# Attention stage of a two-layer kernel: scores on half of TensorE's rows, weighted sums in half bursts, and one merged stage behind the attention

## Chip, cores and metric

The kernel runs on one core of one Trainium2 chip. The metric is the device time of one execution in microseconds (us). The engines are TensorE (PE in the profile, its weight loads PEld), VectorE (DVE), ScalarE (ACT), GpSimd (POOL) and SyncE (SP), which starts most transfers.

## What is computed

A sequence of N = 4096 tokens with C = 256 features passes two layers, each `x = x + s * silu(ffn)`, with `s` an attention over the normalised rows. Layer 0 has a linear agent attention and an eight-expert network, layer 1 a causal softmax attention of 16 heads (head size 16, a linear distance bias) and a product-key lookup. What the change touches is the attention of layer 1:

```python
q = (x @ Wq + bq).reshape(Bb, Ss, H, HD)
k = (x @ Wk + bk).reshape(Bb, Ss, H, HD)
v = (x @ Wv + bv).reshape(Bb, Ss, H, HD)
scores = jnp.einsum('bthd,bshd->bhts', q, k) / jnp.sqrt(jnp.asarray(HD, x.dtype))
scores = scores + alibi[None]
scores = jnp.where(causal[None, None], -jnp.inf, scores)
attn = jax.nn.softmax(scores, axis=-1)
out = jnp.einsum('bhts,bshd->bthd', attn, v).reshape(Bb, Ss, Dd)
return out @ Wo + bo
```

and the preparation of the lookup: `q = gate @ wq.T`, `sim = einsum(q, keys)`, for which the kernel multiplies `wq` and `keys` once ahead of the loop over tokens.

## The kernel before, in words

`build` runs the stages one after another, each a block that all engines enter and leave together: layer 0 (normalise, transpose, route, experts, combine), then layer 1: normalise, transpose, `l1_values` (L764, projections), `l1_attention` (L874), `transpose_rows` of the attention's rows, `l1_output` (L1207, the product with Wo), `lookup_weights` (L1313), `lookup_experts` (L1348).

**The attention** works on 8 pairs of heads. The operands `ka` and `qa` of a pair are 128 partitions by 4096 columns in 16 bits: rows 0 to 53 belong to the first head, rows 64 to 117 to the second. A head's rows hold the high and low halves of the key or query and six special rows for the distance bias and the running maximum. There are two tiles `qa`, one for each head, each with zeros in the other head's rows, so every product of scores runs over all 128 rows of the array.

The queries come in 8 blocks of 512. For block b the work has two parts.

- **Chunks** (288 for a pair): `maxima_scores` (L1106) multiplies 128 queries with up to 512 keys into one of two banks `sq`; VectorE reduces the chunk to its row maxima (L1070). After the last chunk of a block `stage_maxima` (L1044) runs a chain of five to seven small VectorE operations, each waiting for the one before, that writes the block's maxima in two 16-bit halves into `stage`; `turn` (L1155) transposes it on TensorE, and ScalarE copies the rows into `qa` (`take_rows`, L1002).
- **Slots** (144 for a pair): `scores` (L1122) makes two products of 128 keys by 512 queries for one head into one of two double banks `st`; ScalarE takes the exponential of both at once (L999). Slots alternate between the two heads. Two slots, one of each head, are a **group**: `weighted` (L1139) adds its four products with the values, each on 32 columns of the array, into the bank `o4`, in one burst. The last group of a block has 256 queries instead of 512. A group on the diagonal gets the causal mask by an extra product with an identity (L1119 for chunks, L1135 for slots).

After a block, ScalarE copies `o4` to `o_sb` (`copy_block`, L1012), `pick` (L1162) brings its rows into token order by four products in 32 bits, and VectorE divides (`normalise`, L1075).

**The order of the work** is written out by hand: each engine executes `slot` for slot after slot, and chunk `AHEAD + 2 s` belongs to slot `s`, so that chunks are ahead of the slots that need their maxima. On TensorE (L1171) an even slot issues a chunk, two scores, a chunk; an odd slot two scores, two chunks and then the burst of the group before:

```python
                if n % 2 == 0:
                    maxima_scores(i, u, x, x + 1)
                scores(p, uu, n)
                ...
                maxima_scores(i, u, x + 1 - n % 2, x + 2)
                if n % 2 == 1:
                    if n >= 2:
                        weighted(p, uu, n - 3)
```

A chunk waits until VectorE has reduced the chunk two before it; a score waits for the exponential two slots before. The two kinds of wait stand in one in-order queue. A loop with four iterations covers two pairs of heads in each.

**Behind the attention** `transpose_rows` transposes all rows, `l1_output` starts by loading `wo`, `bo` and the two 4 MB lookup tables (L1232), multiplies, adds the bias and stores through two buffers `s_sb`; `lookup_weights` loads its own weights, waits for all of them, multiplies (L1336) and copies; only then does `lookup_experts` load its first rows (L1437) and start with `sims` (L1461).

Of the kernel before, what the change touches and what calls it, by code (L numbers as in the profile page):

```python
# [7 lines left out]
ALU = mybir.AluOpType  # L8
# [714 lines left out]
AHEAD = 2 * QT * NQ + 12  # L723
# [40 lines left out]
def l1_values(nc, mem, d, m):  # L764
# [15 lines left out]
    with nc.Block() as block:  # L780
# [20 lines left out]
        @block.gpsimd  # L801
        def _(pool):

            parts = [(m.vall[:, :, :, HD:HD + 1], 1.0), (m.stage[:, :, :], 0.0), (m.identb[:, :], 0.0),
                     (m.after[:, :], 0.0), (m.before[:, :], 0.0)]
            for u in range(2):
                parts += [(m.vpair[u][:, :, :, HD:], 0.0), (m.ka[u][:, :], 0.0),
                          (m.qa[u][0][:, :], 0.0), (m.qa[u][1][:, :], 0.0)]
# [4 lines left out]
            for mask, op, fill, base, step in ((m.identb, ALU.not_equal, 1.0, 0, -1), (m.after, ALU.is_ge, MASKED, 0, -1),  # L813
                                               (m.before, ALU.is_ge, MASKED, P - QB, 1)):
                nc.gpsimd.affine_select(out=mask[:, :], in_=mask[:, :], compare_op=op, fill=fill, base=base,
                                        pattern=[[step, mask.shape[1]]], channel_multiplier=-step).then_inc(added, 1)
# [57 lines left out]
def l1_attention(nc, mem, d, m):  # L874
# [11 lines left out]
    o_sb = t.sb("o_sb", [P, QB])  # L886
    mxc = t.sb("mxc", [P, 2, QT, NQ])
# [22 lines left out]
    c_pick = Count(mem, "block_picked", NQ)  # L910
# [4 lines left out]
    chunks = [(b, hd, a, k) for b in range(NQ) for hd in range(2) for a in range(QT) for k in range(b + 1)]  # L915
# [9 lines left out]
    def turn_slot(b, nxt):  # L925
        return (chunks_end[b] + nxt * CHUNKS - AHEAD + 1) // 2 + 1

# [16 lines left out]
    COPY, PICK = 1, 6  # L944
# [7 lines left out]
    with nc.Block() as block:  # L952
        @block.sync
        def _(sp):
            def load(p, u, source):
                sp.wait_ge(c_pv.sem, c_pv.at(p, -GROUPS))
                ka, qa = m.ka[u], m.qa[u]
                for hd in range(2):
                    r0 = hd * ROWS
                    h = bass.ds(2 * source + hd, 1)  # L960
                    for which, dst, order in ((0, ka, (0, 1, 0)), (1, qa[hd], (0, 0, 1))):
# [4 lines left out]
                    sp.dma_start(qa[hd][r0 + SPEC:r0 + LO, :], d["qspec"]).then_inc(c_load[u].sem, 16)  # L966
# [23 lines left out]
        def _(act):  # L990
# [11 lines left out]
            def take_rows(p, u, b):  # L1002

                act.wait_ge(c_turn.sem, c_turn.at(p, b + 1))
                for hd in range(2):
                    r = hd * ROWS + SPEC
                    last = nc.scalar.copy(
                        m.qa[u][hd][r:r + NSPEC, b * QB:(b + 1) * QB].rearrange("p (a q) -> p a q", a=QT),
# [21 lines left out]
            for b in range(NQ):  # L1030
                if chunks_end[b] <= AHEAD:
                    take_rows(0, 0, b)
            for s in range(LEAD):
                slot(0, 0, s, began=False)
            with act.Fori(0, PAIRS // 2) as i:
# [5 lines left out]
        def _(vec):  # L1041
            ch = Chain(vec, chain)

            def stage_maxima(p, b):  # L1044

                vec.wait_ge(c_max.sem, c_max.at(p, chunks_end[b]))
                ch.link(nc.vector.tensor_reduce(mx[:, :, :], mxc[:, :, :, 0:b + 1], AXX, ALU.max))
                for hd in range(2):
                    last = nc.vector.tensor_scalar(mx[:, hd, :], mx[:, hd, :], -1.0 / MSCALE,
                                                   m.start[:, bass.ds(2 * p + hd, 1), b], ALU.mult, ALU.add)  # L1050
                ch.link(last)
                vec.wait_ge(c_turn.sem, c_turn.at(p, b))
                if b == 0:
                    for hd in range(2):
                        last = nc.vector.tensor_copy(
                            m.stage[:, :, hd * ROWS + SPEC + 2:hd * ROWS + SPEC + 4],
# [865 lines left out]
```

## Time and profile before

| what | us |
|---|---|
| three runs, median (lowest to highest) | 4601.21 (4598.13 to 4601.38) |
| the profiled execution's own time | 4596.0 |
| its span, first to last instruction | 4594.2 |
| attention, slots running | 803 to 2705 of the span |
| last attention work to the lookup's first product | 2705 to 2799 |

The profile is of one execution; its own time is 1.8 us above its span and 5.2 us below the median of the three runs. In a timeline row the first column is the start, the second the time from the first start to the last end of the merged instructions. Matmuls are pipelined: a product of 512 columns is shown with 0.38 us, but the next can start 0.22 us after it.

### The profile page before, as it was taken

Reading aid. Unit: us, or ns where it says so; the run is one execution under the profiler, and the core shown is the slowest. Engines: PE = TensorE matmul, PEld = TensorE weight load, DVE = VectorE, ACT = ScalarE, POOL = GpSimd, SP = SyncE. Lnnn points to the kernel's source line nnn. Section 1 sums busy time; section 2 is a strip of 40 time slices with the busy share of each in tenths; the row PEclk is TensorE's granted clock in tenths of the full one; section 3 lists DMA queues with packets and bytes.
Section 4 is the critical chain, followed back from the end, with each engine's and each line's share of the span. In section 5 each row is a group of like instructions: output and inputs, shape, how many; then the busy total and the mean of one; then the engine's idle time right before and its main releaser. Section 6 shows DMA issues by size and latency. Waiting matters only on the chain. (4 is left out here: it accounts for less than half of the span.)

```text
span 4594.2 us, 89967 instructions
## 1 busy us (share of the span) xinstructions
PE 3929.9 (86%) x31231; PEld 2469.0 (54%) x31231; DVE 3414.3 (74%) x11060; ACT 2010.6 (44%) x2321; POOL 120.2 (3%) x142
## 2 busy tenths in 40 slices
PE   5899366999989998999899984788888888888888
PEld 4788242333333333333333343677777777777778
DVE  4122455878777777877787855999999999989995
ACT  2011121676757676766566641233333333333332
POOL 1100220000000000000000000000000000000000
PEclk8899686999999999999999996888888888888889
DMA  2588623001010101010101021000000000000000
GB/s 107 208 291 294 202 78 77 1 1 17 1 17 1 17 1 17 1 17 1 17 1 17 1 100 60 9 13 14 13 13 11 11 11 11 11 11 15 12 12 11
DMA packets 95357, 197.87 MB, mean 43 GB/s; under 512 B 16192, under 2 KB 75880, under 8 KB 81768
## 3 DMA queue, kind: packets, MB, share of 16 engines
q1 hardware_dynamic: 84448, 168.40, 11.9%
q0 software_dynamic: 4608, 12.59, 0.8%
q10 hardware_dynamic: 6048, 13.63, 0.8%
q8 instruction: 143, 2.34, 0.2%
q14 instruction: 110, 0.90, 0.1%
HBM read 154.74 MB, written 39.85 MB: 42 GB/s over the span
## 5 line engine op out<-in xcount | busy, mean ns | idle before, releaser
L1070 DVE TENSOR_REDUCE mxc<-sq 128x1 f32<-128x512 f32 (+2 forms) x2394 | 1440.9, 642 | 402.7 <-PE sq L1116 320.6
L999 ACT ACTIVATE pT<-st,abias_pair 128x1024 f32<-128x1024 f32 (+1 forms) x1159 | 1178.9, 1063 | 594.9 <-PE st L1131 459.8
L1116 PE MATMUL sq<-ka,qa 128*128 128x512 f16 (+2 forms) x2394 | 869.7, 374 | 99.5 <-DVE mxc L1070 33.2
L1116 PEld LDWEIGHTS sq<-ka,qa 128*128 128x128 f16 x2394 | 232.3, 97 | 932.4 <-DVE mxc L1070 811.2
L1131 PE MATMUL st<-qa,ka 128*128 128x512 f16 (+1 forms) x2318 | 679.6, 369 | 29.0 <-issue 29.0
L1151 PE MATMUL o<-pT,vpair 128*32 128x512 f32 (+1 forms) x4624 | 594.4, 583 | 0.0
L1529 PE MATMUL ps_up<-arena,G 128*128 128x256 f32 x2048 | 530.4, 428 | 25.1 <-DVE G L1697 25.1
L1529 PEld LDWEIGHTS ps_up<-arena,G 128*128 128x128 f32 x2048 | 444.5, 219 | 101.5 <-DVE G L1697 28.5
L1488 PE MATMUL ps_down<-xh_t,arena 128*128 128x128 f32 x4096 | 471.5, 277 | 5.5 <-ACT G L1552 5.5
L1488 PEld LDWEIGHTS ps_down<-xh_t,arena 128*128 128x128 f32 x4096 | 465.4, 193 | 13.0 <-ACT G L1552 11.5
L1577 ACT ACT_TABLE_LOAD x32 | 41.1, 1283 | 699.2 <-PE ps_up L1529 699.1
L1131 PEld LDWEIGHTS st<-qa,ka 128*128 128x128 f16 x2318 | 223.6, 101 | 172.0 <-issue 30.4
L1711 DVE TENSOR_TENSOR A<-rowX,iota 128x4096 f16<-128x4096 f16 x128 | 284.5, 2284 | 0.0
L1476 PE MATMUL ps_pick<-B,A 128*128 128x32 f16 x8192 | 241.0, 185 | 45.5 <-DVE G L1697 45.4
L1476 PEld LDWEIGHTS ps_pick<-B,A 128*128 128x128 f16 x8192 | 231.3, 102 | 54.0 <-DVE G L1697 52.1
L1552 ACT ACTIVATE G<-ps_down 128x512 f32<-128x512 f32 x256 | 150.2, 597 | 243.7 <-PE ps_down L1488 243.2
L1697 DVE TENSOR_TENSOR G<-ps_pick,G 128x512 f32<-128x512 f32 x256 | 173.2, 686 | 48.3 <-PE ps_pick L1476 47.5
L612 ACT ACTIVATE h<-ps_h,tab 128x128 f32<-128x128 f32 x160 | 45.6, 368 | 304.4 <-PE ps_h L540 304.4
L1559 ACT COPY steps<-rise 128x4096 f16<-128x4096 f16 x32 | 115.3, 3605 | 127.9 <-DVE rise L1649 127.9
L1151 PEld LDWEIGHTS o<-pT,vpair 128*32 128x32 f32 x4624 | 92.0, 108 | 141.7 <-ACT pT L999 86.5
L540 PEld LDWEIGHTS ps_h<-xe,w 128*128 128x128 f32 x1280 | 150.5, 194 | 4.2 <-DVE xe L578 2.3
L540 PE MATMUL ps_h<-xe,w 128*128 128x128 f32 x1280 | 151.0, 277 | 1.6 <-DVE xe L578 1.6
(250 smaller groups left out, 4269.8 us busy)
## 6 DMA issues: line engine op xcount, KB each, us to landing
w<-in_w SPq DMA_DIRECT2D x80, 1024.0 KB
kq<-halves SPq DMA_DIRECT2D x8, 1024.0 KB, 3.9
ka<-kq SPq DMA_DIRECT2D x54, 128.0 KB
qa<-kq SPq DMA_DIRECT2D x54, 128.0 KB
sorted_x<-blank SPq DMA_DIRECT2D x5, 1024.0 KB, 9.0
xs<-sorted_x SPq DMA_DIRECT2D x40, 128.0 KB
sorted_y<-y ACTq DMA_DIRECT2D x40, 128.0 KB, 1.7
x_rows<-in_x SPq DMA_DIRECT2D x4, 1024.0 KB, 9.8
```

What stands on the lines that cost most here:

```text
L540: last = mm(ps_h[b % 2][:, f // 4, (f % 4) * P:(f % 4 + 1) * P], w1[b][:, c, f * P:(f + 1) * P], xe[b % 2][:, c, :], start=(c == 0), stop= ...
L999: nc.scalar.activation(pT[s % 4][:, :, q0:], st[:, s % 2, :, q0:], ACT.Exp, bias=abias[u][:, hd, kt:kt + 1]).then_inc(c_exp.sem, 1)
L1070: nc.vector.tensor_reduce(mxc[:, hd, a, k:k + 1], sq[:, n % 2, 0:w], AXX, ALU.max).then_inc(c_max.sem, 1)
L1116: last = mm(sq[:, n % 2, 0:w], m.qa[uu][hd][:, q:q + P], m.ka[uu][:, k * QB:k * QB + w], start=True, stop=(k < b))
L1131: last = mm(st[:, s % 2, j, q0:], m.ka[u][:, kt * P:(kt + 1) * P], m.qa[u][hd][:, b * QB + q0:(b + 1) * QB], start=True, stop=(r < 0))
L1151: last = mm(o4[r:r + 32, q0:], m.vpair[u][:, GK * g + j, hd, :], pT[(s + hd) % 4][:, j, q0:], start=(g == 0), stop=(g == GK * b + 1))
L1476: last = mm(ps_p[g % 2][:, j, :], A[:, k, :], B[:, half, k, :], start=(half == 0), stop=(half == 1))
L1488: last = mm(ps_h[g % 2][:, j, :], m.down[:, c, g * HB + j, :], xh[:, c, :], start=(c == 0), stop=(c == CC - 1))
L1529: last = mm(ps_o[:, 0:C], G[:, j, :], m.up[:, j, :], start=(j == 0), stop=(j == JJ - 1))
L1552: nc.scalar.activation(G[:, g * HB:(g + 1) * HB, :], ps_h[g % 2][:, :, :], ACT.Gelu).then_inc(c_g.sem, 1)
L1697: v.tensor_tensor(part, ps_p[g % 2][:, :, :].rearrange("p t j -> p j t"), part, ALU.mult).then_inc(c_w.sem, 1)
L1711: last = v.tensor_tensor(A[:, k:k + P // 4, :].rearrange("p t (g r) -> p t g r", r=RL), rowX[:, k:k + P // 4, :].unsqueeze(2).broadcast_to ...
```

## The change

Seven things are changed.

- There is one `qa` for both heads, and each product of scores, chunk or slot, uses the 54 rows of its head alone, so it sits on the upper or the lower half of the array. The mask is applied by two products of 64 rows in place of one of 128.
- Chunks are ordered in twos that alternate between the heads; with `AHEAD` 6 larger, both chunks of a slot are of the slot's own head.
- The burst of a group is cut in two: 256 queries in an odd slot, the other 256 in the even slot after it (the last group of a block stays in one piece).
- TensorE's order in every slot is: first score, chunk, half burst, second score, chunk.
- The operations of `stage_maxima` are spread over the four chunks after a block's end, with their waits moved to the next step; `turn` comes three slots later.
- `pick` runs in two halves in two slots, `o_sb` has two buffers, and the reciprocal and the division are placed in a later slot each.
- `transpose_rows`, `l1_output` and `lookup_weights` become one stage: transposes and products alternate by groups of four tiles, all loads are issued at its start, the stores have four buffers, the first lookup table is loaded early in the attention and the second when the last rows have been transposed; the lookup's third step waits for the tables.

```diff
-AHEAD = 2 * QT * NQ + 12
+AHEAD = 2 * QT * NQ + 18
...
-    o_sb = t.sb("o_sb", [P, QB])
-    mxc = t.sb("mxc", [P, 2, QT, NQ])
+    o_sb = [t.sb(f"o_sb{b}", [P, QB]) for b in range(2)]
+    mxc = [t.sb(f"mxc{b}", [P, 2, QT, NQ]) for b in range(2)]
...
-    chunks = [(b, hd, a, k) for b in range(NQ) for hd in range(2) for a in range(QT) for k in range(b + 1)]
+    blocks = [[(a, k) for a in range(QT) for k in range(b + 1)] for b in range(NQ)]
+    chunks = [(b, hd, a, k) for b in range(NQ) for x in range(0, len(blocks[b]), 2) for hd in (1, 0)
+              for a, k in blocks[b][x:x + 2]]
...
-        return (chunks_end[b] + nxt * CHUNKS - AHEAD + 1) // 2 + 1
+        return (chunks_end[b] + nxt * CHUNKS - AHEAD + 1) // 2 + TURN
...
-    COPY, PICK = 1, 6
+    COPY, PICK, TURN = 1, 4, 4
...
-                act.wait_ge(c_pick.sem, c_pick.at(p, b))
-                nc.scalar.copy(o_sb[:, :], o4[:, :]).then_inc(c_osb.sem, 1)
+                act.wait_ge(c_pick.sem, c_pick.at(p, b - 1))
+                nc.scalar.copy(o_sb[b % 2][:, :], o4[:, :]).then_inc(c_osb.sem, 1)
...
-                    if n + 1 == chunks_end[b]:
-                        stage_maxima(pp, b)
+                    since = n - chunks_end[b - 1] if b else n
+                    if since < 4 and (b or x >= CHUNKS):
+                        stage_maxima(pp if b else pp - 1, (b - 1) % NQ, since)
...
-                    last = mm(sq[:, n % 2, 0:w], m.qa[uu][hd][:, q:q + P], m.ka[uu][:, k * QB:k * QB + w],
+                    used, half = slice(hd * ROWS, hd * ROWS + LO + HD), slice(hd * ROWS, (hd + 1) * ROWS)
+                    last = mm(sq[:, n % 2, 0:w], m.qa[uu][used, q:q + P], m.ka[uu][used, k * QB:k * QB + w],
                               start=True, stop=(k < b))
                     if k == b:
-                        last = mm(sq[:, n % 2, a * P:w], m.identb[:, :], m.after[:, :], start=False, stop=True)
+                        for y in range(2):
+                            last = mm(sq[:, n % 2, a * P:w], m.below_one[half, y, :], m.from_masked[half, y, :],
+                                      start=False, stop=(y == 1))
...
+                split = g < GK * b + 1
+                if part and not split:
+                    return
+                lo, hi = (part * QB // 2, (part + 1) * QB // 2) if split else (q0, QB)
...
-                        last = mm(o4[r:r + 32, q0:], m.vpair[u][:, GK * g + j, hd, :], pT[(s + hd) % 4][:, j, q0:],
-                                  start=(g == 0), stop=(g == GK * b + 1))
+                        last = mm(o4[r:r + 32, lo:hi], m.vpair[u][:, GK * g + j, hd, :], pT[(s + hd) % 4][:, j, lo:hi],
+                                  start=(g == 0 and part == 0), stop=(g == GK * b + 1))
...
-                if n % 2 == 0:
-                    maxima_scores(i, u, x, x + 1)
-                scores(p, uu, n)
+                scores(p, uu, n, 0)
+                maxima_scores(i, u, x, x + 1)
+                s0 = n - 3 - (n % 2 == 0)
+                if s0 >= 0:
+                    weighted(p, uu, s0, int(n % 2 == 0))
+                elif began:
+                    weighted(p - 1, 1 - uu, s0 + SLOTS, int(n % 2 == 0))
+                scores(p, uu, n, 1)
                 turned_now = turn_at(n)
...
-                maxima_scores(i, u, x + 1 - n % 2, x + 2)
-                if n % 2 == 1:
-                    if n >= 2:
-                        weighted(p, uu, n - 3)
-                    elif began:
-                        weighted(p - 1, 1 - uu, n - 3 + SLOTS)
-                done = block_before(n, PICK)
-                if done and (began or not done[1]):
-                    pick(p - 1 if done[1] else p, done[0], c_rows.at(p, turns_until(n)))
+                maxima_scores(i, u, x + 1, x + 2)
+                for part in range(2):
+                    done = block_before(n, PICK + part)
+                    if done and (began or not done[1]):
+                        pick(p - 1 if done[1] else p, done[0], c_rows.at(p, turns_until(n)), part)
...
-    c = Memory(nc, sems)
-    attT = c.sb("attT", [P, CC, N])
-    transpose_rows(nc, mem, "att", m.ident, m.att, attT)
-    l1_output(nc, mem, d, m, attT)
...
+            turn(0)
+            pe.wait_ge(wo_in, 32)
+            for g in range(G):
+                if g + 1 < G:
+                    turn(g + 1)
+                project(g)
+            pe.wait_ge(keys_in, 32)
...
+                    last = nc.tensor.matmul(turned[:, c, half, k:k + KEYS], wq[:, g, c * P:(c + 1) * P],
+                                            keys[:, g, :], start=True, stop=True)
...
-    lookup_weights(nc, mem, d, m)
+    l1_output(nc, mem, d, m)
```

## Rows read from the trace of the kernel before

**Rows 1.** Page, part 1: busy us of each engine, share of the span, instructions.
```profile
PE 3929.9 (86%) x31231; PEld 2469.0 (54%) x31231; DVE 3414.3 (74%) x11060; ACT 2010.6 (44%) x2321; POOL 120.2 (3%) x142
```

**Rows 2.** Stretches: busy us of each engine (instructions), then PEclk, DMA share, GB/s.
```profile
745.00:803.00 58.00, 41.27 (x116) 10.41 (x117) 45.82 (x92) 3.46 (x6) 0.00 (x0) 0.50 0.14 20
803.00:2705.00 1902.00, 1784.95 (x11067) 629.71 (x11065) 1488.74 (x2787) 1283.06 (x1354) 9.09 (x14) 0.99 0.05 8
...
2765.00:2797.00 32.00, 13.92 (x64) 13.73 (x64) 2.45 (x2) 0.00 (x0) 0.00 (x0) 0.53 0.40 143
```

**Rows 3.** Groups of instructions by line, from 803 to 2705 us.
```profile
L1070 DVE TENSOR_REDUCE mxc<-sq 128x1 f32<-128x512 f32 (+3 forms) x2319 | 1398.1, 643 | 366.0 <-PE sq L1116 311.2 <-PE sq L1119 35.7
L999 ACT ACTIVATE pT<-st,abias_pair 128x1024 f32<-128x1024 f32 (+1 forms) x1158 | 1177.8, 1063 | 594.9 <-PE st L1131 459.8 <-PE st L1135 132.5
...
L1135 PE MATMUL st<-before,identb 128*128 128x128 bf16 (+1 forms) x520 | 121.4, 247 | 0.0
L1119 PE MATMUL sq<-after,identb 128*128 128x128 bf16 x515 | 113.3, 220 | 0.0
...
L1007 ACT COPY qa<-misc 6x512 f16<-6x512 f16 x130 | 75.0, 577 | 9.2 <-PE misc L1159 6.5
...
L1015 ACT COPY o_sb<-o 128x512 f32<-128x512 f32 x65 | 38.0, 585 | 13.2 <-PE misc L1167 13.2
```

**Rows 4.** Timeline of one group, all engines, 1666.3 to 1671.2 us.
```profile
1665.41 2.12 ACT L999 ACTIVATE pT<-st,abias_pair 128x1024 f32<-128x1024 f32 x2 [1.02 <-PE st L1131]
...
1666.56 1.07 PE L1151 MATMUL o<-pT,vpair 128*32 128x512 f32 x8
...
1667.56 0.39 PE L1116 MATMUL sq<-ka,qa 128*128 128x512 f16 x1
...
1667.79 0.59 PE L1131 MATMUL st<-qa,ka 128*128 128x512 f16 x2
1667.99 2.58 DVE L1070 TENSOR_REDUCE mxc<-sq 128x1 f32<-128x512 f32 x4 [0.77 <-PE sq L1116]
...
1668.43 0.60 PE L1131 MATMUL st<-qa,ka 128*128 128x512 f16 x2
1668.50 2.12 ACT L999 ACTIVATE pT<-st,abias_pair 128x1024 f32<-128x1024 f32 x2 [0.97 <-PE st L1131]
...
1668.87 0.91 PE L1116 MATMUL sq<-ka,qa 128*128 128x512 f16 x2
...
1669.70 1.07 PE L1151 MATMUL o<-pT,vpair 128*32 128x512 f32 x8
```

**Rows 5.** Timeline at the end of a loop iteration, 1272 to 1292 us.
```profile
1275.49 0.64 PE L1151 MATMUL o<-pT,vpair 128*32 128x256 f32 x8
...
1276.06 0.39 PE L1116 MATMUL sq<-ka,qa 128*128 128x512 f16 x1
...
1276.88 1.03 PE L1167 MATMUL misc<-pick,o_sb 128*128 128x34 f32 x8
...
1287.82 1.03 PE L1131 MATMUL st<-qa,ka 128*128 128x512 f16 x2 [9.91 <-issue]
```

**Rows 6.** Groups of the whole span: products in 32 bits on the full array.
```profile
L834 PE MATMUL ps_kq<-arena,wkq 128*128 128x512 f32 x128 | 55.1, 593 | 0.0
```

**Rows 7.** Timeline behind the attention, 2690 to 2900 us.
```profile
2706.64 7.18 PE L193 MATMUL att_ps<-ident,arena 128*128 128x128 f32 x64 [2.00 <-PEq L952]
...
2718.49 15.77 PE L1244 MATMUL ps_o<-wo,attT 128*128 128x256 f32 x64 [4.67 <-DMA bo<-in_bo]
...
2745.01 2.59 DVE L1255 TENSOR_TENSOR s_sb<-ps_o,bo 128x1024 f32<-128x1024 f32 x2 [16.39 <-DMA s<-s_sb]
...
2746.29 15.73 PE L1244 MATMUL ps_o<-wo,attT 128*128 128x256 f32 x64 [12.03 <-DVE s_sb L1255]
...
2780.66 13.92 PE L1336 MATMUL ps_wk<-keys,wq 128*128 128x64 f32 x64 [18.64 <-DMA iota<-in_iota]
...
2799.40 6.10 PE L1466 MATMUL ps_sims<-wk,xs_t 128*128 128x512 f32 x8 [4.82 <-DMA xs_t<-xgT]
```

More of the change, by code:

```diff
@@ L811, in _ @@
                 pool.wait_ge(added, k + 1)
[L813 to L816, printed above, removed]
+            for hd in range(2):
+                r = slice(hd * ROWS, (hd + 1) * ROWS)
+                for mask in (m.from_one, m.from_masked):
+                    nc.gpsimd.affine_select(out=mask[r, :, :], in_=mask[r, :, :], compare_op=ALU.is_ge, fill=0.0, base=0,
+                                            pattern=[[-ROWS, 2], [1, P]], channel_multiplier=-1).then_inc(added, 1)
+                for mask, w in ((m.below_one, P), (m.below_masked, QB)):
+                    nc.gpsimd.affine_select(out=mask[r, :, :], in_=mask[r, :, :], compare_op=ALU.is_ge, fill=0.0,
+                                            base=w - P - 1, pattern=[[ROWS, 2], [-1, w]],
+                                            channel_multiplier=1).then_inc(added, 1)
         @block.tensor
@@ L942, in picks_before @@
         return sum(first_slot[b] + PICK < s for b in range(NQ)) - 1
-    COPY, PICK = 1, 6
+    COPY, PICK, TURN = 1, 4, 4
+    early = [b for b in range(NQ) if turn_slot(b, 0) < 0]
     def block_before(s, lag):
@@ L960, in load @@
                     h = bass.ds(2 * source + hd, 1)
[L961 removed]
+                    for which, dst, order in ((0, ka, (0, 1, 0)), (1, qa, (0, 0, 1))):
                         for half, r in zip(order, (0, HD, LO)):
@@ L1029, in _ @@
             act.sem_inc(c_osb.sem, c_osb.credit)
-            for b in range(NQ):
-                if chunks_end[b] <= AHEAD:
-                    take_rows(0, 0, b)
+            for b in early:
+                take_rows(0, 0, b)
             for s in range(LEAD):
                 slot(0, 0, s, began=False)
+            act.dma_start(*m.down_load).then_inc(m.tables_in, 16)
             with act.Fori(0, PAIRS // 2) as i:
@@ L1042, in _ @@
             ch = Chain(vec, chain)
[L1044 to L1056, printed above, removed]
-                            m.slopes[:, bass.ds(2 * p + hd, 1), :].broadcast_to([P, QT, 2]))
-                    ch.link(last)
-                hi = m.stage[:, :, :].rearrange("p a (h r) -> p h a r", h=2)
-                ch.link(nc.vector.tensor_copy(hi[:, :, :, SPEC], mx[:, :, :]))
-                nc.vector.tensor_tensor(hi[:, :, :, SPEC + 1], mx[:, :, :], hi[:, :, :, SPEC],
-                                        ALU.subtract).then_inc(c_stage.sem, 1)
@@ L1139, in weighted @@
-            def weighted(p, u, s):
+                used, half = slice(hd * ROWS, hd * ROWS + LO + HD), slice(hd * ROWS, (hd + 1) * ROWS)
+                if j == 0:
+                    if g == 0 and hd == 0:
+                        pe.wait_ge(c_rows.sem, c_rows.at(p, b + 1))
+                    pe.wait_ge(c_exp.sem, c_exp.at(p, s - 1))
+                kt = GK * g + j
+                r = kt - QT * b
+                last = mm(st[:, s % 2, j, q0:], m.ka[u][used, kt * P:(kt + 1) * P],
+                          m.qa[u][used, b * QB + q0:(b + 1) * QB], start=True, stop=(r < 0))
@@ L1141, in weighted @@
+                if r >= 0:
+                    w = (r + 1) * P - q0
+                    for y in range(2):
+                        last = mm(st[:, s % 2, j, q0:q0 + w], m.from_one[half, y, :], m.below_masked[half, y, QB - w:],
+                                  start=False, stop=(y == 1))
+                if j == GK - 1:
+                    last.then_inc(c_st.sem, 1)
+            def weighted(p, u, s, part):
                 b, g, _ = slots[s]
                 q0 = QB // 2 if g == GK * b + 1 else 0
-                pe.wait_ge(c_exp.sem, c_exp.at(p, s + 2))
+                split = g < GK * b + 1
+                if part and not split:
+                    return
+                lo, hi = (part * QB // 2, (part + 1) * QB // 2) if split else (q0, QB)
+                if part == 0:
+                    pe.wait_ge(c_exp.sem, c_exp.at(p, s + 2))
@@ L1421, in stages, with run @@
         return i < NT, 1 <= i <= NT, 2 <= i <= NT + 1, i + 1 < NT, i >= 3
-    def run(eng, step):
-        for i in range(3):
+    def run(eng, step, first=0):
+        for i in range(first, 3):
             step(i, True)
@@ L1532, in _ @@
             sims(0)
-            run(pe, step)
+            for i in range(2):
+                step(i, True)
+            pe.wait_ge(m.tables_in, 32)
+            run(pe, step, 2)
         @block.scalar
```

240 lines of the change are left out of this document (150 added, 90 removed).

## The prediction

> **What bounds the kernel now.** I read the page first: TensorE is busy 86% of the span, VectorE 74%, ScalarE 44% [rows 1]. Shares over the whole span mix stages, so I cut it by stages. The attention's slots take 1902 us of it, with the granted clock at 0.99 of full speed, that is at 2.4 GHz; VectorE is busy 78% of that stretch, ScalarE 67%, and TensorE's 94% is a sum of pipelined lengths, not of its queue's time [rows 2]. Next I asked who waits. VectorE idles 366 us before its chunk reductions, nearly all for the product it reduces; ScalarE idles 595 us before its exponentials, all for scores [rows 3]. So both wait for TensorE, and the question is what TensorE does meanwhile. The timeline of one group answers it [rows 4]: from one burst to the next 3.14 us pass, 1.00 us of them from the burst's start to the next chunk. While the burst runs, neither a chunk nor a score comes out: VectorE then sits 0.77 us idle and ScalarE 0.97 us. The queue itself is not full: eight products of 512 columns at 0.22 us (1667.56 to 1667.79, the shown 0.39 is latency) are 1.72 us, and the burst costs 1.09 us (below), 2.81 of 3.14. The average over the 576 groups is 1902 / 576 = 3.30 us; the 0.16 us above the typical group (92 us in all) are loop ends, each with a stop of some 10 us that no wait explains [rows 5], three of them, and block ends. Behind the attention, 94 us pass to the lookup's first product, much of it waiting for loads and stores [rows 7].
>
> **The price of a burst.** A full burst takes 1.00 us to the next product, one of 256 queries 0.57 us (1275.49 to 1276.06) [rows 4, 5]. Streaming doubles from one to the other, so the fixed part is 0.14 us. Going in costs more: the last chunk before a burst starts at 1669.39 (0.91 less 0.39 after 1668.87), the burst at 1669.70, 0.31 us instead of 0.22, though the exponentials it needs had ended at 1667.53 [rows 4]. So a whole burst costs 1.09 us, a half burst 0.66 us, and cutting one in two adds 0.23 us to TensorE's queue. The Trainium skill (TensorEngine Tiling, Key Properties) speaks against this cut: changing the tiling mode drains the engine. The trace agrees, with the 0.09 us in and 0.14 us around that were just read; by the rule the array drains at every half burst, twice as often as now.
>
> **Do two halves run together?** This is the term that decides. In the new order every slot ends with a chunk on one half of the array, and the next slot begins with a score on the other; all else in a slot shares a half. If those two overlap, 0.22 us goes per slot. No row of before has a product on half the rows. The nearest rows are the four column strips of a burst: eight records of 512 columns in 32 bits finish in 1.00 us [rows 4], where on the full array one such record takes 55.1 / 128 = 0.43 us, eight 3.44 us [rows 6]. Strips of columns overlap nearly fully, so I take the halves of rows to overlap fully; the bounds are 0 and 0.22 us per slot. The Trainium skill (TensorE: Matmul & The Clock Gate, Part 3) says the same of row groups: products on different ones run concurrently, a few ns apart. No run here shows it yet.
>
> **A full group after.** TensorE's queue for two slots: eight products less two that overlap, 6 x 0.22 = 1.31 us, and two half bursts, 1.33 us: 2.63 us. VectorE needs four reductions, 2.58 us with the last one's full length, 2.5 us each time [rows 4]. ScalarE's ring is longer: from a slot's first score to its second lie a score, a chunk and a half burst, 0.22 + 0.22 + 0.66 = 1.10 us; the second score is shown with 0.38 us, the exponential starts 0.12 us after its end (1668.38 to 1668.50) and takes 1.06 to 1.11 us, and the score two slots later waits for it. That is 2.71 us without any time for the release, 2.83 us if that also takes 0.12 us; I take 2.76 us, as other waits in the row groups resolve faster. All three engines come close together, the ring last. Gain: 3.14 - 2.76 = 0.38 us for 512 full groups, **195 us**. For the 64 short groups I count nothing: their bursts stay whole.
>
> What the change adds to that:
>
> - Masks are doubled: 515 more products of 128 columns (0.055 us) and 520 of 128 or 256 (0.055 or 0.11 us) [rows 3], 28 + 43 = 71 us of queue. TensorE has some 0.13 us a group to spare behind the ring, and a chunk's mask may lie beside the other half's score; I take half, **35 us**, with 0 and 71 as bounds.
> - `take_rows` and `copy_block` are 113 us of ScalarE [rows 3]. Today they hide in its idle third. Afterwards ScalarE has only 0.63 us of 2.76 free, and what stands in front of an exponential lengthens the ring. I take **25 us**, bounds 0 and 50.
> - `pick` and `turn` use the whole array and now stand among products on half of it: 128 half picks and 64 turns, a drain each. I take the 0.09 us of a burst's entry, **17 us**; bounds 0 and 34 (both ways).
> - Taken away: the small VectorE chain no longer stands between two chunks, the turn comes when its input is long there, the copy of a block no longer waits for the pick (13.2 us [rows 3]), and a pick of 1.03 us no longer holds the queue in one piece [rows 5]. The block ends are about 40 of the 92 us above; I take **20 us**, bounds 0 and 40.
> - The loop's stops stay. The 4 MB table early in the attention meets DMA engines that are 5% busy [rows 2]: nothing; if the first heads' loads waited for it, some 10 us once. The GpSimd masks are made while the projections run: nothing.
>
> Attention: 195 - 35 - 25 - 17 + 20 = **138 us less**.
>
> **The merged stage.** Now 2705.2 to 2799.4, 94 us. After: entry 1.4 us; `bo` lands some 4 us after the entry, beside the first transposes; all transposes 7.2, products 15.8 + 15.7, the keys 13.9, a copy 1.2, and from there to the lookup's first product the 3.6 us of today: about 62 us. What goes are the waits: 16.39 us for a store held up by the tables, 12.03 us of TensorE behind it, 18.64 us for the lookup's own loads [rows 7]. The keys ran at a granted clock of 0.53 [rows 2]; coming straight behind dense products they may take 7 us instead of 14. So 32 to 41 us; I take **36**. The second table has some 20 us to land before the lookup's third step needs it, and is then alone on the queues.
>
> Ahead of the slots, six more chunks at 0.62 us, less some of the small chains: **2 us more**, at a clock of 0.50 in that stretch as now [rows 2].
>
> **Sum.** The profiled execution took 4596.0 us; 4596.0 - 138 - 36 + 2 = 4424 us. It stood 5.2 us below the median of the three runs, so on the runs' scale I say 4429 us. A measurement of this kernel can tell about 0.2%, 9 us, from no change.
>
> **Rivals.**
>
> - **The halves don't overlap; the change loses** (10%). Place: TensorE's queue at each of 1152 slot boundaries. A full group is then 8 x 0.22 + 2 x 0.66 = 3.05 us of queue, and nothing is left to hide the rest: 0.09 x 512 = 46 us won, against 71 of masks, 34 of drains and 25 of picks that now stand in a full queue: 84 us lost, 34 won behind the attention, 4646, so about 4650 us. For it: nothing of before shows the halves together. Against: the strips of columns do. It decides where the overlap stays under 50 / 1152 = 0.04 us of 0.22.
> - **Half of the overlap** (12%), say 0.1 us a boundary, since the score's wait or its weight load comes late: 2.85 us a group, 148 - 71 - 25 - 34 + 20 = 38 us, and 34 behind: about 4530 us.
> - **VectorE becomes the bound** (6%): the ring is shorter than I add up, and four reductions of 0.63 us set 2.52 us: 0.62 x 512 = 317, less masks and drains 52, and 34 behind: 4297, about 4300 us.
> - **The clock falls** (3%). In the stretch ahead of the slots the granted clock is 0.50 with TensorE busy 41 of 58 us [rows 2], so being busy for two thirds did not raise it there. If products on half the rows left the attention at 1.2 GHz, streaming doubles: 6 x 0.43 + 2 x 1.1 = 4.8 us a group, about 5450 us. Against: the new queue is denser than today's, which keeps 0.99.
>
> The forecast itself has 67%, and 2% go to no change within 0.2% (a weak overlap that just pays for its drains). Its own ends follow from the bounds: ring 2.71 with the mild terms, 220 + 20 + 39, gives 4320; ring 2.83 with the hard ones, 159 - 71 - 50 - 34, gives about 4565. The range leaves out VectorE as the bound and both slow cases: 4335 to 4565. Faster: 67 + 12 + 6, one less for the forecast's slow tail, 84%; same 4%; slower 12%.
>
> **What would show it.** Right: from half burst to half burst some 1.38 us, a chunk's and the next score's product starting within hundredths of a us of each other at each slot boundary, VectorE's idle time before its reductions from 366 to about 150 us, and ScalarE's release being the last wait at a slot's first score. The lookup's first product should come some 60 us after the attention. Wrong: a score that starts 0.22 us after the other half's chunk (no overlap); a half burst that costs over 0.7 us with its entry; a granted clock under 0.9 in the attention; stops at the loop's ends that grow with the longer instruction stream.

## The result, and the profile after

The kernel after takes 4550.5 us (median of four runs, 4535.3 to 4562.7) against 4599.7 us before on the same chip: a ratio of 0.9892 [0.9861, 0.9922], 49 us less where 172 were forecast. The profiled execution took 4562.7 us, the longest of the four and 12 us above their median, with a span of 4561.0 us. Two differences of the traces come first: from the last attention work to the lookup's first product 58 us instead of 94, and from the first exponential of the attention to the last 1880.9 us instead of 1885.4. So the merged stage gave what was expected of it, and the attention, forecast to lose 138 us, lost 5 in this execution.

The page's part 1 after (busy us, share, instructions), against [rows 1]:

```profile
PE 3997.5 (88%) x36407; PEld 2542.9 (56%) x36407; DVE 3367.5 (74%) x10997; ACT 2056.2 (45%) x2322; POOL 103.3 (2%) x142
```

Stretches of the kernel after, with the columns of [rows 2]; the last two rows are the stretch ahead of the end of the loop's first iteration, and that end:

```profile
745.00:803.00 58.00, 44.59 (x149) 14.49 (x149) 44.01 (x90) 3.46 (x6) 0.00 (x0) 0.50 0.22 30
803.00:2705.00 1902.00, 1847.04 (x16220) 699.86 (x16220) 1445.65 (x2730) 1328.93 (x1355) 9.08 (x14) 0.95 0.06 10
...
1260.00:1284.00 24.00, 23.82 (x232) 9.73 (x228) 18.55 (x35) 16.42 (x19) 1.29 (x2) 1.00 0.31 45
1284.00:1312.00 28.00, 18.66 (x99) 7.30 (x98) 8.26 (x16) 6.80 (x8) 0.00 (x0) 0.51 0.24 30
```

The attention's granted clock is 0.95 where it was 0.99. It isn't evenly lower: there are stretches at 1.2 GHz (0.50), as the last row shows: TensorE, busy 23.82 of the 24 us ahead, is busy 18.66 of 28 there, around the stop that ends the iteration. Added up from the trace's record of the clock, without the stretch in which the attention begins, they are 174 us in 20 stretches, before 37.5 us in 4. Groups of lines, 803 to 2705 us, against [rows 3]:

```profile
L1083 DVE TENSOR_REDUCE mxc<-sq 128x1 f32<-128x512 f32 (+3 forms) x2325 | 1413.0, 643 | 452.7 <-PE sq L1139 300.8 <-PE sq L1143 139.8
L1006 ACT ACTIVATE pT<-st,abias_pair 128x1024 f32<-128x1024 f32 (+1 forms) x1159 | 1228.3, 1066 | 563.8 <-PE st L1157 367.1 <-PE st L1162 181.9
L1139 PE MATMUL sq<-ka,qa 54*128 54x512 f16 (+3 forms) x2324 | 745.1, 375 | 26.0 <-DVE mxc L1083 17.7
```

VectorE was to idle some 150 us before its reductions, in place of 366; it idles 453, still for products. The timeline of a typical group says why (all engines; L1139 chunk, L1157 score, L1184 half burst, L1083 reduction, L1006 exponential):

```profile
1680.93 0.64 PE L1184 MATMUL o<-pT,vpair 128*32 128x256 f32 x8
...
1681.50 0.39 PE L1157 MATMUL st<-qa,ka 54*128 54x512 f16 x2
...
1681.73 0.52 PE L1139 MATMUL sq<-ka,qa 54*128 54x512 f16 x2
1681.86 0.09 PEld L1139 LDWEIGHTS sq<-ka,qa 54*128 54x128 f16 x1 [0.25 <-DVE mxc L1083]
1682.00 2.28 ACT L1006 ACTIVATE pT<-st,abias_pair 128x1024 f32<-128x1024 f32 x2 [0.59 <-PE st L1157]
1682.14 2.54 DVE L1083 TENSOR_REDUCE mxc<-sq 128x1 f32<-128x512 f32 x4 [0.34 <-PE sq L1139]
...
1682.18 0.64 PE L1184 MATMUL o<-pT,vpair 128*32 128x256 f32 x8
...
1682.75 0.39 PE L1157 MATMUL st<-qa,ka 54*128 54x512 f16 x1
...
1682.97 0.38 PE L1139 MATMUL sq<-ka,qa 54*128 54x512 f16 x1
1683.17 0.09 PEld L1157 LDWEIGHTS st<-qa,ka 54*128 54x128 f16 x1 [0.19 <-ACT pT L1006]
1683.17 0.39 PE L1157 MATMUL st<-qa,ka 54*128 54x512 f16 x1
1683.48 0.09 PEld L1139 LDWEIGHTS sq<-ka,qa 54*128 54x128 f16 x1 [0.22 <-DVE mxc L1083]
1683.49 0.39 PE L1139 MATMUL sq<-ka,qa 54*128 54x512 f16 x1
...
1683.80 0.64 PE L1184 MATMUL o<-pT,vpair 128*32 128x256 f32 x8
...
1684.38 0.39 PE L1157 MATMUL st<-qa,ka 54*128 54x512 f16 x2
...
1684.60 0.52 PE L1139 MATMUL sq<-ka,qa 54*128 54x512 f16 x2
```

From burst to second burst (1680.93 to 1683.80) pass 2.87 us; before, 3.14 [rows 4]; forecast, 2.76. Read it as a ring: the chunk at 1681.73 is reduced from 1682.14, the one at 1681.86 behind it; when this second reduction is done, the chunk that waited for its bank starts, at 1683.49; 0.31 us behind it the half burst, 0.58 behind that the score, and 0.22 behind the score, on the same half of the array, the chunk that corresponds to the first one, at 1684.60. While burst and score pass, no chunk can run, and VectorE waits 0.34 us.

Behind the attention (TensorE's timeline, against [rows 7]):

```profile
2738.94 7.07 PE L1383 MATMUL ps_o<-wo,attT 128*128 128x256 f32 x32
2745.85 7.25 PE L1399 MATMUL att_turned<-keys,wq 128*128 128x64 f32 x64
2761.27 4.64 PE L1552 MATMUL ps_sims<-wk,xs_t 128*128 128x512 f32 x5 [8.17 <-DMA xs_t<-xgT]
```

The keys take 7.25 us, before 13.92; the waits for the store and for the lookup's loads are gone. What is left ahead of the lookup's first product is the wait for its first rows, 8.17 us (before, 4.82).

### The profile page after: what moved, and what is told of

It is laid out like the page before. It is cut to its first block and busy times, and to the rows that moved or that the text cites. A ratio compares the mean times of both kernels' runs of the same rounds, so it can differ in the third digit from the quotient of the medians.

```text
span 4561.0 us, 100196 instructions
## 1 busy us (share of the span) xinstructions
PE 3997.5 (88%) x36407; PEld 2542.9 (56%) x36407; DVE 3367.5 (74%) x10997; ACT 2056.2 (45%) x2322; POOL 103.3 (2%) x142
## 5 line engine op out<-in xcount | busy, mean ns | idle before, releaser
L1083 DVE TENSOR_REDUCE mxc<-sq 128x1 f32<-128x512 f32 (+2 forms) x2400 | 1456.0, 641 | 485.9 <-PE sq L1139 306.6
L1006 ACT ACTIVATE pT<-st,abias_pair 128x1024 f32<-128x1024 f32 (+1 forms) x1159 | 1228.3, 1066 | 563.8 <-PE st L1157 367.1
L1139 PE MATMUL sq<-ka,qa 54*128 54x512 f16 (+2 forms) x2400 | 783.1, 380 | 60.4 <-DVE mxc L1083 25.6
L1157 PE MATMUL st<-qa,ka 54*128 54x512 f16 (+1 forms) x2318 | 713.5, 385 | 26.6 <-issue 22.1
L1184 PE MATMUL o<-pT,vpair 128*32 128x256 f32 x8728 | 724.4, 405 | 0.0
L1157 PEld LDWEIGHTS st<-qa,ka 54*128 54x128 f16 x2318 | 184.6, 93 | 569.6 <-issue 498.8
L1139 PEld LDWEIGHTS sq<-ka,qa 54*128 54x128 f16 x2400 | 221.2, 95 | 268.1 <-DVE mxc L1083 202.9
L1184 PEld LDWEIGHTS o<-pT,vpair 128*32 128x32 f32 x8728 | 174.3, 109 | 284.7 <-issue 250.9
L1162 PE MATMUL st<-below_masked,from_one 64*128 64x256 bf16 (+1 forms) x1040 | 157.4, 255 | 0.0
L1143 PE MATMUL sq<-from_masked,below_one 64*128 64x128 bf16 x1092 | 155.1, 225 | 0.0
```

The costliest lines, as they stand in the source:

```text
L1006: nc.scalar.activation(pT[s % 4][:, :, q0:], st[:, s % 2, :, q0:], ACT.Exp, bias=abias[u][:, hd, kt:kt + 1]).then_inc(c_exp.sem, 1)
L1083: nc.vector.tensor_reduce(mxc[b % 2][:, hd, a, k:k + 1], sq[:, n % 2, 0:w], AXX, ALU.max).then_inc(c_max.sem, 1)
L1139: last = mm(sq[:, n % 2, 0:w], m.qa[uu][used, q:q + P], m.ka[uu][used, k * QB:k * QB + w], start=True, stop=(k < b))
L1143: last = mm(sq[:, n % 2, a * P:w], m.below_one[half, y, :], m.from_masked[half, y, :], start=False, stop=(y == 1))
L1157: last = mm(st[:, s % 2, j, q0:], m.ka[u][used, kt * P:(kt + 1) * P], m.qa[u][used, b * QB + q0:(b + 1) * QB], start=True, stop=(r < 0))
L1162: last = mm(st[:, s % 2, j, q0:q0 + w], m.from_one[half, y, :], m.below_masked[half, y, QB - w:], start=False, stop=(y == 1))
```

## Experiments

Each kernel was timed against the kernel before on its own chip (4593.5 to 4598.1 us there). The group is the commonest interval between two exponentials of one head in blocks 4 to 7; the attention is its first to its last exponential; the last column is the time at 1.2 GHz within it, without the stretch in which it begins.

| kernel | us | ratio [95%] | group | attention | 1.2 GHz |
|---|---|---|---|---|---|
| before | 4599.7 | | 3.14 | 1885 | 38 |
| after | 4550.5 | 0.9892 [0.9861, 0.9922] | 2.87 | 1881 | 174 |
| e1, merged stage alone | 4556.2 | 0.9911 [0.9894, 0.9928] | 3.14 | 1882 | 34 |
| e2, 128 rows | 4543.4 | 0.9888 [0.9872, 0.9905] | 3.08 | 1868 | 41 |
| e3, whole bursts | 4728.8 | 1.0303 [1.0269, 1.0336] | 3.30 | 2035 | 113 |
| e4, picks in one piece | 4505.1 | 0.9799 [0.9782, 0.9815] | 2.87 | 1836 | 85 |
| e5, heads swapped | 4392.2 | 0.9558 [0.9542, 0.9574] | 2.69 | 1712 | 58 |
| e6, operation beside reductions | 4546.8 | 0.9881 [0.9862, 0.9899] | 2.89 | 1879 | 150 |
| e7, early scores twice | 4569.8 | 0.9937 [0.9920, 0.9953] | 2.87 | 1893 | 126 |
| e8, e4 and e5 | 4381.4 | 0.9532 [0.9516, 0.9548] | 2.69 | 1704 | 51 |
| e9, reductions delayed | 4725.1 | 1.0300 [1.0277, 1.0323] | 3.15 | 2036 | 246 |
| e10, e2 and e5 | 4541.3 | 0.9884 [0.9868, 0.9901] | 3.08 | 1868 | 38 |
| e11, e8 with early full rows | 4479.2 | 0.9747 [0.9730, 0.9763] | 2.69 | 1804 | 82 |
| e12, e9 and e5 | 4523.9 | 0.9836 [0.9819, 0.9852] | 3.00 | 1849 | 85 |

**e1: the merged stage alone.** The attention and the projections of before, with the stages behind them merged and the first table loaded early, by one line ahead of the attention's loop:

```diff
+            act.dma_start(*m.down_load).then_inc(m.tables_in, 16)
             with act.Fori(0, PAIRS // 2) as i:
```

> The attention of before, with the merged stage and the early tables alone. Theory A (the merged stage gives 36 us by taking waits away, the attention of the change gives almost nothing on balance): 4600 - 36 = 4564 us, the attention's 144 slots of a pair at 231.6 us in the median as before. Rival (the stage's gain comes from the attention leaving the clock and the queues in another state, or the early table delays the first pairs): less than 20 us won, 4580 or more.

Measured 4556.2: 40 us less than before. From the last attention work on, its rows are those of the kernel after:

```profile
2747.48 7.25 PE L1361 MATMUL att_turned<-keys,wq 128*128 128x64 f32 x64
2762.84 5.90 PE L1514 MATMUL ps_sims<-wk,xs_t 128*128 128x512 f32 x8 [8.11 <-DMA xs_t<-xgT]
```

So 40 of the change's 49 us come from here. All that it does to the attention nets some 9 us in the medians, and the two intervals overlap.

**e2: 128 rows instead of 54.** Two `qa` tiles with zeros and single masks as before, all else as after.

```diff
-                    last = mm(sq[:, n % 2, 0:w], m.qa[uu][used, q:q + P], m.ka[uu][used, k * QB:k * QB + w],
+                    last = mm(sq[:, n % 2, 0:w], m.qa[uu][hd][:, q:q + P], m.ka[uu][:, k * QB:k * QB + w],
```

> The changed kernel with products of scores on all 128 rows again (two tiles qa, one mask product), all else changed. Theory A (halves that overlap shorten the queue, but the chunk banks, the extra tile switches at picks and turns and a lower granted clock in the short blocks give nearly all of it back): TensorE's queue sets the pace at 1.72 + 1.33 = 3.05 us a full group, no stretch of the attention below 2.4 GHz beyond the few of before, picks and turns without extra switches: about 228 us a pair against 231.6 before and 235 changed, so about 4535 us, no slower than the changed kernel. Rival B (the overlap of the halves is what the change gains, at the full 0.25 us a group): 3.15 us or more a group and about 4620 us.

Measured 4543.4, level with the kernel after (the intervals overlap): half rows, the centre of the change, bring nothing in the form they have there. The group is 3.08 us, about the 3.05 of a full queue (1.72 for eight products, 1.33 for two half bursts); half rows shorten it to 2.87. Adding each block's best time over the eight pairs gives 227.8 us here and 223.9 after, so half rows win 31 us there. What the blocks take above their best is 48 us here and 92 after, 44 lost again; nearly all of the 92 lie in blocks with a stretch at 1.2 GHz.

**e3: whole bursts.** The burst stays in one piece in the odd slots.

```diff
-                split = g < GK * b + 1
+                split = False
```

> The changed kernel with whole bursts in odd slots, as before, and all else changed. Theory A (with the halves overlapping, a group lasts as long as the ring of the two chunk banks around a burst: 0.31 into the burst, 1.00 of burst, 0.22 for a score, 0.42 for the chunk to come out, then the reductions): about 3.2 us a full group instead of 2.9, so some 100 us more than the changed kernel, 4650 us. Rival C (the doubled drains of the half bursts are what ate the gain): faster than the changed kernel, 4500 us or less.

Measured 4728.8, 178 us more than after, where A said about 100; its group came near (3.30 for 3.2). Cutting the burst is worth more than its drains cost. The idea that doubled drains ate the gain has fallen.

**e4: picks in one piece.** All four picks of a block stand in slot PICK + 1.

```diff
-                for a in range(part * QT // 2, (part + 1) * QT // 2):
+                for a in range(QT):
...
-                for part in range(2):
+                for part in range(1, 2):
```

> The changed kernel with each block's four picks in one piece in the later of the two slots. Theory A (every visit to the full array costs an entry of 0.09 and an exit of about 0.1 us and keeps the halves of two slots apart): one visit less per block, about 0.5 us for 64 blocks, 30 us less than the changed kernel, 4520 us. Rival D (what counts is how long TensorE withholds chunks in one piece; half picks spare VectorE): no gain or a loss, 4550 to 4570 us.

Measured 4505.1, 45 us less than after, more than A's 30. In the kernel after, the group with the two half picks takes 4.40 us in blocks 3 to 6, 2.2 a slot and 1.53 more than a typical group; the pick's group before takes 3.64 to 3.70 in blocks 3, 5 and 6, some 0.5 more than its typical 3.14. TensorE's timeline of the kernel after shows both (L1202 pick):

```profile
1762.30 0.38 PE L1139 MATMUL sq<-ka,qa 54*128 54x512 f16 x1
1762.81 0.60 PE L1202 MATMUL misc<-pick,o_sb 128*128 128x34 f32 x4
1763.34 0.39 PE L1157 MATMUL st<-qa,ka 54*128 54x512 f16 x1
...
1764.67 0.38 PE L1139 MATMUL sq<-ka,qa 54*128 54x512 f16 x1
1764.98 0.63 PE L1202 MATMUL misc<-pick,o_sb 128*128 128x34 f32 x4
1765.55 0.39 PE L1157 MATMUL st<-qa,ka 54*128 54x512 f16 x1
```

A half pick holds the queue 0.53 to 0.57 us, it starts 0.51 and 0.31 behind the chunk, and behind it the slot's score and chunk line up again. With one piece the group still takes 3.9 to 4.3 us; with the order of e5 (below) and half picks it takes 3.4 to 3.6. So the order around the picks does more than their number. Of the 45 us some 16 are seen in the blocks' best times (their sum falls from 223.9 to 221.9 us); the other 29 go with the fewer stretches at 1.2 GHz.

**e5: the heads of the chunks swapped.** One edit: a slot's two chunks belong to the other head than its scores.

```diff
-    chunks = [(b, hd, a, k) for b in range(NQ) for x in range(0, len(blocks[b]), 2) for hd in (1, 0)
+    chunks = [(b, hd, a, k) for b in range(NQ) for x in range(0, len(blocks[b]), 2) for hd in (0, 1)
               for a, k in blocks[b][x:x + 2]]
```

> The changed kernel with one edit: the chunks of a slot belong to the other head than its scores, so that after a half burst the slot's second score and its chunk lie on different halves. Theory A (a full group lasts as long as the ring of the two chunk banks, 2.9 us: the last chunk before a burst waits for a reduction, then 0.31 into the burst, 0.57, 0.22 for a score, 0.42 for the next chunk to come out): the chunk no longer stands behind the score, 0.22 us less a group, about 100 us less in all, 4450 us, VectorE's idle time before its reductions about 100 us lower. Rival E (ScalarE's ring sets the pace; now a chunk that waits for VectorE stands ahead of the next slot's first score): 4550 us or more.

Measured 4392.2, 158 us less than after, where A expected about 100: with this order the kernel takes less than the 4429 us that were forecast for the other. The timelines of ScalarE (first line) and TensorE:

```profile
1640.93 2.21 ACT L1006 ACTIVATE pT<-st,abias_pair 128x1024 f32<-128x1024 f32 x2 [0.52 <-PE st L1157]
...
1641.03 0.64 PE L1184 MATMUL o<-pT,vpair 128*32 128x256 f32 x8
1641.60 0.39 PE L1157 MATMUL st<-qa,ka 54*128 54x512 f16 x1
1641.61 0.39 PE L1139 MATMUL sq<-ka,qa 54*128 54x512 f16 x1
1642.10 0.39 PE L1157 MATMUL st<-qa,ka 54*128 54x512 f16 x1
1642.19 0.38 PE L1139 MATMUL sq<-ka,qa 54*128 54x512 f16 x1
1642.50 0.64 PE L1184 MATMUL o<-pT,vpair 128*32 128x256 f32 x8
1643.07 0.39 PE L1157 MATMUL st<-qa,ka 54*128 54x512 f16 x1
1643.08 0.39 PE L1139 MATMUL sq<-ka,qa 54*128 54x512 f16 x1
...
1643.72 0.64 PE L1184 MATMUL o<-pT,vpair 128*32 128x256 f32 x8
```

Score and chunk start 0.01 us apart behind each burst, so the 0.22 us of the score has left the chunks' ring: 2.87 - 0.22 = 2.65. The group is 2.69. VectorE's idle time before its reductions falls from 453 to 285 us. Now ScalarE's ring binds: the score at 1642.10 starts when the first of the two exponentials shown has ended (1640.93 + 1.11 = 1642.04); its weight load waits 0.41 us for that.

**e8: e4 and e5 together**, both diffs above.

> Both edits that may pay, the picks of a block in one piece and the chunks of a slot on the other head than its scores. Theory A: both gains add, 4505 less some 90, about 4415 us. Rival E: no better than the whole picks alone, 4505 us or more.

Measured 4381.4, the best version, 0.9532 of the time before. Over e5 the whole picks still bring 11 us; the two gains don't add up to 203. In e5 most of the 1.2 GHz stretches are gone already, and the pick's group in blocks 3 to 5 takes 3.4 to 3.7 us in one piece, 3.55 in two.

**e6 and e9: is it the chunks' ring?** e6 put a small VectorE operation in front of each reduction; in e9 (the diff) the reduction also waits for it.

```diff
                     vec.wait_ge(c_sq.sem, c_sq.at(pp, n + 1))
+                    nc.vector.memset(idle[:, :], 0.0).then_inc(c_idle.sem, 1)
+                    vec.wait_ge(c_idle.sem, c_idle.at(pp, n + 1))
```

> The changed kernel with one more VectorE operation of one column, some 0.07 us, ahead of each chunk's reduction; its result is not used. Theory A (the ring of the chunk banks sets the pace, with two reductions in it): 0.14 us more a full group, at 576 groups some 80 us, 4630 us. Rival E (ScalarE's ring sets the pace, VectorE has 0.4 us of 2.9 free): within 15 us of the changed kernel, 4565 us.

Measured 4546.8, no change, but this tested nothing: the 0.06 us memset ran beside a reduction, and reductions still followed each other after 0.61 us.

> The kernel after, with a small VectorE memset in front of every chunk reduction that the reduction now waits for (a semaphore between them), so that the chunk's bank is given back later by d, the length of the memset with its hand-over; from the hand-overs of some 0.05 to 0.1 us in the trace I expect d of 0.1 to 0.15 us. It tells what sets a typical group of 2.875 us. A, the ring of the two chunk banks (product, reduction, product, with the burst and the score between): all four reductions of a group stand on it, a group grows by 4 d, 0.4 to 0.6 us, 512 groups by 200 to 300: 4750 to 4850 us. G, ScalarE's ring (score, exponential, score): VectorE has 0.33 us a group to spare, so the group grows by 4 d less 0.33, 0.07 to 0.27 us: 4585 to 4690 us.

Measured 4725.1, between the two. The rows show more; VectorE, then TensorE:

```profile
1690.25 0.06 DVE L1085 MEMSET idle<- 128x1 f32 x1
1690.35 0.69 DVE L1087 TENSOR_REDUCE mxc<-sq 128x1 f32<-128x512 f32 x1
1690.99 0.06 DVE L1085 MEMSET idle<- 128x1 f32 x1
1691.10 0.69 DVE L1087 TENSOR_REDUCE mxc<-sq 128x1 f32<-128x512 f32 x1
```

```profile
1689.81 0.77 PE L1144 MATMUL sq<-ka,qa 54*128 54x512 f16 x2
...
1691.85 0.39 PE L1144 MATMUL sq<-ka,qa 54*128 54x512 f16 x1 [0.16 <-DVE mxc L1087]
1692.16 0.64 PE L1189 MATMUL o<-pT,vpair 128*32 128x256 f32 x8
1692.73 0.39 PE L1162 MATMUL st<-qa,ka 54*128 54x512 f16 x2
1692.96 0.77 PE L1144 MATMUL sq<-ka,qa 54*128 54x512 f16 x2
```

A reduction now follows the last after 0.75 us: d is 0.14. The ring can be read off: chunk 1689.81, two reductions that end at 1691.79, chunk 1691.85, burst, score, chunk 1692.96: 3.15 us. Theory A put all four reductions of a group on the ring (2.87 + 0.56 = 3.43) and was wrong in that; only two stand on it, and 2.87 + 0.28 = 3.15 is what came. G wanted 3.10 and a VectorE without gaps; four times 0.75 leave 0.15 us idle.

**e10: 128 rows and heads swapped**, the diffs of e2 and e5.

> Two edits on the kernel after: 128-row products (as in the run with full rows) and the heads of the chunks swapped. It tells why the swap gave 158 us. A, because with the swap the chunk behind a half burst stands on the other half of the array than the score in front of it: with 128 rows there is one half only, so the swap must do nothing; 4543 us as with full rows alone, within 15. H, because the swap spaces the chunks better for VectorE or starts a block with the other head's maxima, whatever the array does: most of the gain comes here too, 4400 to 4470 us.

Measured 4541.3; e2 had 4543.4. A holds: the swap does nothing where every product of scores uses all 128 rows. H has fallen.

**e7, e11, e12: the stretches at 1.2 GHz.** In e7 (first diff) the second score of the first 24 slots of a pair is issued twice; in e11 (second diff, for scores and chunks) the first 24 slots of e8 use 128 rows, while their masks stay on half rows; e12 is e9 with the diff of e5.

```diff
-                last = mm(st[:, s % 2, j, q0:], ...)
+                for more in range(1 if j and s < 24 else 0, -1, -1):
+                    last = mm(st[:, s % 2, j, q0:], ...)
```

```diff
+FULL = 24
...
+                if s < FULL:
+                    used = slice(0, P)
```

> The changed kernel with the second score product of each slot issued twice in the first 24 slots of a pair (the short blocks), the second over the first. Theory A (the granted clock falls in the short blocks because products on half the rows, two at a time, leave TensorE too little at work): the time at 1.2 GHz in the attention falls from 174 us to under 100, and although 0.1 to 0.2 us of queue are added to 192 slots, some 30 us, the total is no more than 4560 us. Rival F (the clock falls for another reason, at the turns and picks): 150 us or more at 1.2 GHz, and the added 30 us show, 4580 us.

Measured 4569.8, 19 us more, with 126 us at 1.2 GHz: between the two expectations, so it decides neither. Denser work at a pair's start lowers the time at 1.2 GHz and doesn't end it.

> The fastest version so far (picks in one piece, heads swapped; 4381 us) with 128-row products in the first 24 of each pair's 144 slots (blocks 0 to 2), where the granted clock dips to 1.2 GHz; half rows in the other 120. A, the half-row products in these slots bring the dips: time at 1.2 GHz in the attention falls from 136 to under 60 us, worth some 40 us; 12 of 72 groups lose the overlap, 0.39 us each in 8 pairs, 37 us: about 4380 us, level. F, the thin work at a pair's start brings them, whatever rows it uses: low time stays near 130 us and the time rises to some 4420 us.

Measured 4479.2, 98 us more than e8, and 82 us at 1.2 GHz where e8 has 51 (the 136 of the expectation counted time behind the attention as well). A has fallen. F's sign is right, its size not: in pairs without a stretch at 1.2 GHz, blocks 0 to 2 grew by 10.2 us (46.9 against 36.7), some 82 in all, not 37. In e10, with 128 rows throughout, these blocks take 39.7 us, so the likely cause is that 128-row products and half-row masks alternate here; no run takes that apart.

> The kernel after with its chunks' heads swapped (4392 us) and the same delayed reductions as in the run before (a memset that each reduction waits for; reductions then follow each other after 0.75 us instead of 0.61). It tells what brings the stretches at 1.2 GHz, of which the swapped kernel has three (58 us, all where the loop ends) and the kernel after twenty (174 us). The ring with the swap is 2.87 - 0.22 = 2.65 us, and two delays of 0.14 in it make 2.93; four reductions on VectorE alone make 3.00: a group of some 3.0 us, 0.31 more, 512 x 0.31 = 159 us. P, TensorE's waiting brings them (it now waits as long as in the kernel after): over 120 us at 1.2 GHz, and with it 4570 to 4620 us. Q, the order brings them (a chunk behind a score on the same half), not the waiting: under 80 us at 1.2 GHz, and 4530 to 4560 us.

Measured 4523.9 with 85 us at 1.2 GHz: just outside Q's bounds (4530 to 4560, under 80), far from P's (from 4570, over 120). P has fallen. The group of 3.00 us came as worked out. With the same delay, the unswapped e9 has 246 us at 1.2 GHz. So with this order most of these stretches don't come, even with longer waits. But e4 keeps the order of after, changes the picks alone, and has 85 us: the order isn't all. What brings them stays open.

## Why the prediction was wrong

- **Sign and range held, the number didn't**: 4429 was said, 4550 came, inside 4335 to 4565, near its far end. That the range held is in part luck: its far end was made of masks, copies and drains at their bounds, not of what follows.
- **The prices of bursts: right.** A half burst to the next product takes 0.57 us, chunk to half burst 0.31 (1683.49 to 1683.80). The Trainium skill (TensorEngine Tiling, Key Properties) states a drain at each change of tiling mode. The trace agrees, at the price that the rows of before gave; e3 shows that the cut pays all the same.
- **Do two halves run together: right**, and the first rival is out: the two scores at 1681.50 merge into one row of 0.39 us. But it happens at one of a group's two slot boundaries, and between two scores, not a chunk and a score. At the other the score waits 0.19 us for ScalarE and starts at 1683.17, 0.20 behind the chunk. The half bursts are 1.25 and 1.62 us apart, not 1.38 each. So half of the second rival's picture was there, and its numbers (2.85 us a group, 4530) lie nearest to what came. Its reason, TensorE's queue as the limit, was not: the queue isn't full, the chunk at 1683.49 waits for VectorE, and e9 lengthens the group by VectorE's delays.
- **"All three engines come close together, the ring last": here it failed.** The step followed ScalarE's ring as a ring, but took VectorE by its sum only (2.5 us) and TensorE by its queue (2.63). The chunks' two banks make a ring through both, in which burst and score stand one behind the other: 2.875 us, not 2.76, and outside the step's own bounds of 2.71 to 2.83. The step also saw the overlap only where a slot ends; whether the chunk behind the burst can use it, it didn't ask. 0.115 x 512 = 59 us. With e5's order the step's 2.76 is nearly right: 2.69, and ScalarE's release the last wait.
- **Masks, copies, drains, less the relief of block ends: 57 us said, 94 came.** The typical group gained 0.265 x 512 = 136 us, but in each block's best time only (229.1 - 223.9) x 8 = 42 are left. Mis-sized were the picks, 17 us with the turns: their group's excess over a typical one grew from some 0.5 to 1.53 us, an estimated 1.0 us a block or over 60 in all. Masks, copies and relief were not measured one by one. In e5 the same sum, with 0.45 x 512 = 230 and (229.1 - 208.4) x 8 = 166, leaves 64.
- **"The clock falls" (3%)** was priced as all or nothing. It came in part: 136 us more at 1.2 GHz. What it cost is read from what the blocks took above their best: 92 us in all pairs after (1883 - 8 x 223.9), 55 before, so 37 us. Of the 92, 90 lie in the 22 blocks that hold a stretch at 1.2 GHz; the loop's stops are in both figures.
- 59 + 37 + 37 = 133 us, which is the 138 forecast less the 5 that came. The three are defined so that they must add up; the sum is no proof of the parts. Nor are they independent: e5 and e4 each take away part of the last.
- **The merged stage: right**, 36 said, 36 in the traces, 40 measured alone. Loop stops and the prelude (first exponential 4 us later, 2 said) are no part of the miss.

## What to carry to other kernels

Where two engines hand a pair of buffers back and forth, add up the whole ring, with everything that stands between the two hand-overs in the queue of either engine; a sum of busy time for each engine misses it. When products can share the array by halves, choose the order so that what follows an operation on all rows starts on both halves at once: here swapping two numbers was worth 158 us. Time each part of a large change by itself, since one part had hidden what the other had not brought.

## Hardware behaviour that was not expected

Products on different halves of the rows start out of program order. TensorE's timeline of the kernel after, at a diagonal (L1143 the two mask products of a chunk, L1157 the score of the next slot, which stands behind both in the program):

```profile
1640.55 0.22 PE L1143 MATMUL sq<-from_masked,below_one 64*128 64x128 bf16 x1
1640.58 0.39 PE L1157 MATMUL st<-qa,ka 54*128 54x512 f16 x1
1640.61 0.21 PE L1143 MATMUL sq<-from_masked,below_one 64*128 64x128 bf16 x1
...
1641.78 0.40 PE L1157 MATMUL st<-qa,ka 54*128 54x512 f16 x2
1642.01 0.58 PE L1139 MATMUL sq<-ka,qa 54*128 54x512 f16 x2
```

At 1641.78 two scores of two slots start together, and the chunk that stands between them comes 0.23 us later. In these rows each half works like a queue of its own, and nothing passes the bursts.

The stretches at 1.2 GHz come with half-row products and change with their order: 174 us in the kernel after and 246 in e9, 58 with the heads swapped (three stretches, each where the loop ends), 85 with the order of after and picks in one piece (e4), 34 to 41 with 128 rows throughout. Neither denser work (e7) nor full rows at a pair's start (e11) removed them, and longer waits with the swap brought only 27 us more (e12). Their cause was not found.
